# Operands moved from SBUF to PSUM, queries split in two float32r halves, and a node update without splitting, in a two-layer graph network

## The edit

The MLP's third layer writes the copy that VectorE splits to PSUM (ps_h3) and not to SBUF. The projection also writes its queries as a high and a low float32r half (q_split); spreading them is two float32r products, where it was one in float32. ScalarE writes the exponentials twice, to PSUM (ps_exp, in the bank of the spread queries) for VectorE's product and to m for the sums, and computes the places. Spreading waits for the weighted values. The gathered rows have four buffers, not three. The node update multiplies by Wf in float32, adds bf by a product with a row of ones, and drops the split of r1T and of Wf; the last node tile, to which no edge belongs, is updated first, and the others come two steps earlier.

```diff
@@ build_project
+        ps_h3 = ps_r
...
+                after(sync, q_lo_ready, t + 1)
+                sync.dma_start(dram["q_split_t"][t, :, 0:HD], q_hi[:, j, :].bitcast(F32)).then_inc(out_q[j], 16)
+                sync.dma_start(dram["q_split_t"][t, :, HD:2 * HD], q_lo[:, j, :].bitcast(F32)).then_inc(out_q[j], 16)
...
+            def round_q(i, n):
+                t, j = 4 * i + n, n % 2
+                dve.wait_ge(q_ready, t + 1)
+                dve.tensor_copy(q_hi[:, j, :], q_out[:, j, :]).then_inc(q_hi_ready, 1)
+
+            def split_q(i, n):
+                t, j = 4 * i + n, n % 2
+                dve.wait_ge(q_hi_ready, t + 1)
+                dve.tensor_tensor(q_lo[:, j, :], q_out[:, j, :], q_hi[:, j, :].bitcast(F32), ALU.subtract).then_inc(q_lo_ready, 1)
...
-            software_pipeline(dve, tiles, 4, [(1, scales), (3, add_residual), (4, subtract_high), (6, add_bias), (0, moments)])
+            software_pipeline(dve, tiles, 4, [(1, scales), (3, add_residual), (6, add_bias), (4, subtract_high), (6, round_q),
+                                              (0, moments), (6, split_q)])
...
-                dve.tensor_tensor(parts[g % 4][HID:P, :], h3[HID:P, g % 2, :], parts[g % 4][HID:P, :].bitcast(F32),
+                dve.tensor_tensor(parts[g % 4][HID:P, :], ps_h3[g % 2][HID:P, :], parts[g % 4][HID:P, :].bitcast(F32),
...
-                act.activation(h3[HID:P, g % 2, :], ps_third[g % 2][HID:P, :], ACT.Silu,
+                act.activation(ps_h3[g % 2][HID:P, :], ps_third[g % 2][HID:P, :], ACT.Silu,
@@ build_attention
+    order = [node_tiles - 1, *range(node_tiles - 1)]
...
-        windows_done = min(2 * ((t + 1) * P + SLACK) / w["nodes_per_window"], blocks)
-        starts.append(max(math.ceil(windows_done) + 8, starts[-1] + 4 if starts else 0))
+        windows_done = min(2 * (t * P + SLACK) / w["nodes_per_window"], blocks)
+        starts.append(max(math.ceil(windows_done) + 6, starts[-1] + 4 if starts else 0))
...
-        rows = s.sb("rows", [P, 3, U, 2 * HD])
+        rows = s.sb("rows", [P, 4, U, 2 * HD])
...
+        ps_exp = [ps_q[:, b, 0, 0:U * H] for b in range(2)]
...
-                after(pool, msg_ready, k - 2)
+                after(pool, msg_ready, k - 3)
...
-                dve.tensor_scalar(place[:, 0:t], record[:, k % 4, 0:t, 0], w["src_base"][:, v:v + 1], None,
-                                  ALU.subtract).then_inc(place_ready, 1)
...
-                                  rows[:, k % 3, 0:t, HD:2 * HD].rearrange("p u (h d) -> p u h d", h=H),
-                                  m[:, b, 0:t, HD:AW].unsqueeze(3).to_broadcast([P, t, H, DK]),
+                                  rows[:, k % 4, 0:t, HD:2 * HD].rearrange("p u (h d) -> p u h d", h=H),
+                                  ps_exp[b][:, 0:t * H].rearrange("p (u h) -> p u h", h=H).unsqueeze(3).to_broadcast([P, t, H, DK]),
                                   ALU.mult).then_inc(msg_ready, 1)
...
-            def subtract_high(t):
-                dve.wait_ge(hi_ready, t + 1)
-                after(dve, multiplied2, t)
-                dve.tensor_tensor(r1T_lo[:, :, :], r1T[:, :, :], r1T_hi[:, :, :].bitcast(F32),
-                                  ALU.subtract).then_inc(lo_ready, 1)
...
-                dve.tensor_tensor(dense[:, :], ps_back, w["bf"][:, :], ALU.add).then_inc(dense_ready, 1)
-                dve.wait_ge(dense_ready, t + 1)
-                dve.scalar_tensor_tensor(out=w["xh"][:, t, :], in0=dense[:, :], scalar=0.0, in1=w["xh"][:, t, :],
+                dve.scalar_tensor_tensor(out=w["xh"][:, order[t], :], in0=ps_back, scalar=0.0, in1=w["xh"][:, order[t], :],
                                          op0=ALU.max, op1=ALU.add).then_inc(x2_ready, 1)
...
-                timetable(steps, [(3, on_block, score_edges), (4, on_tile, subtract_high), (6, on_tile, add_residual),
-                                  (0, on_block, find_near), (1, on_tile, normalise_sums), (7, on_tile, scales), (2, {0: 0}, split_wf),
-                                  (3, on_block, weigh_values)])
+                timetable(steps, [(6, on_tile, scales), (3, on_block, score_edges), (0, on_block, find_near),
+                                  (5, on_tile, add_residual), (1, on_tile, normalise_sums), (3, on_block, weigh_values)])
...
+            def find_place(k):
+                t, v = size(k), k // 2
+                if k == 0:
+                    act.wait_ge(minus_ready, 1)
+                act.wait_ge(record_in[k % 4], 16 * (k // 4 + 1))
+                after(act, same_ready, k - 1)
+                act.activation(place[:, k % 2, 0:t], record[:, k % 4, 0:t, 0], ACT.Identity,
+                               bias=minus_base[:, v:v + 1]).then_inc(place_ready, 1)
...
                 act.wait_ge(score_ready, k + 1)
+                act.activation(ps_exp[k % 2][:, 0:t * H], score[:, k % 2, 0:t * H],
+                               ACT.Exp, scale=float(DK) ** -0.5).then_inc(exp_ready, 1)
                 after(act, summed, k - 1)
                 act.activation(m[:, k % 2, 0:t, HD:AW], score[:, k % 2, 0:t * H].rearrange("p (u h) -> p u h", h=H),
-                               ACT.Exp, scale=float(DK) ** -0.5).then_inc(exp_ready, 1)
+                               ACT.Exp, scale=float(DK) ** -0.5).then_inc(weight_ready, 1)
...
-                after(pe, prod_ready, k - 1)
+                after(pe, msg_ready, k - 1)
                 for u in range(size(k)):
-                    pe.matmul(ps_q[:, k % 2, u, :], near_t[:, k % 2, u * P:(u + 1) * P], q_window[:, v % 3, :],
-                              start=True, stop=True).then_inc(spread, 1)
+                    places = near_t[:, k % 2, u * P:(u + 1) * P]
+                    pe.matmul(ps_q[:, k % 2, u, :], places, q_window[:, v % 3, 0:HD].bitcast(F32R), start=True, stop=False)
+                    pe.matmul(ps_q[:, k % 2, u, :], places, q_window[:, v % 3, HD:2 * HD].bitcast(F32R),
+                              start=False, stop=True).then_inc(spread, 1)
...
+                pe.matmul(ps_back, ones[:, :], w["bf"][0:1, :], start=True, stop=False)
                 for c in range(4):
-                    pe.matmul(ps_back, r1T_hi[:, c, :], w["wf_hi"][:, c, :], start=(c == 0), stop=False)
-                    pe.matmul(ps_back, r1T_hi[:, c, :], w["wf_lo"][:, c, :], start=False, stop=False)
-                    last = pe.matmul(ps_back, r1T_lo[:, c, :], w["wf_hi"][:, c, :], start=False, stop=(c == 3))
+                    last = pe.matmul(ps_back, r1T[:, c, :], w["wf"][:, c, :], start=False, stop=(c == 3))
```

More of the change, by code:

```diff
@@ L325, in build_project @@
         q_out = s.sb("q_out", [P, 2, HD])
+        q_hi = s.sb("q_hi", [P, 2, HD], F32R)
+        q_lo = s.sb("q_lo", [P, 2, HD], F32R)
         kv_out = s.sb("kv_out", [P, 2, 2 * HD])
@@ L351, in build_project @@
         out_q = [s.cleared_sem(f"out_q{j}") for j in range(2)]
+        q_hi_ready, q_lo_ready = s.cleared_sem("q_hi_ready"), s.cleared_sem("q_lo_ready")
         out_kv = [s.cleared_sem(f"out_kv{j}") for j in range(2)]
@@ L418, in _ @@
             for j in range(2):
-                sync.wait_ge(out_q[j], 16 * tiles // 2)
+                sync.wait_ge(out_q[j], 48 * tiles // 2)
                 sync.wait_ge(out_kv[j], 16 * tiles // 2)
@@ L536, in add_bias @@
                 dve.wait_ge(multiplied, t + 1)
-                after(dve, out_q[j], 16 * (2 * i + n // 2))
+                after(dve, out_q[j], 48 * (2 * i + n // 2))
                 dve.tensor_tensor(q_out[:, j, :], ps_q[j][:, :], w["bqkv"][:, 0:HD], ALU.add).then_inc(q_ready, 1)
@@ L722, in build_attention @@
     node_tiles = n_rows // P
-    done_at = [min(-(-((t + 1) * P + SLACK) // w["nodes_per_window"]), tiles // W) for t in range(node_tiles)]
+    order = [node_tiles - 1, *range(node_tiles - 1)]
+    done_at = [0] + [min(-(-((t + 1) * P + SLACK) // w["nodes_per_window"]), tiles // W) for t in range(node_tiles - 1)]
     starts = []
     for t in range(node_tiles):
-        windows_done = min(2 * ((t + 1) * P + SLACK) / w["nodes_per_window"], blocks)
-        starts.append(max(math.ceil(windows_done) + 8, starts[-1] + 4 if starts else 0))
+        windows_done = min(2 * (t * P + SLACK) / w["nodes_per_window"], blocks)
+        starts.append(max(math.ceil(windows_done) + 6, starts[-1] + 4 if starts else 0))
     steps = starts[-1] + 10
@@ L741, in landed @@
     def landed(k):
-        return 16 * sum(size(b) for b in range(k % 3, k + 1, 3))
+        return 16 * sum(size(b) for b in range(k % 4, k + 1, 4))
     with ExitStack() as ctx:
@@ L758, in build_attention @@
         record = s.sb("record", [P, 4, U, 2], I32)
[L759 to L762, removed]
+        place = s.sb("place", [P, 2, U])
         with ExitStack() as shared:
@@ L776, in build_attention @@
         r1T = s.sb("r1T", [P, 4, P])
[L777 to L780, removed]
+        hT = s.sb("hT", [P, D])
+        ones = s.sb("ones", [1, P])
+        minus_base = s.sb("minus_base", [P, tiles // W])
```

(101 more changed lines are left out.)

32 lines of the change are left out of this document (5 added, 27 removed).

## The program it belongs to

```python
h = relu(layernorm(x))
# layer 0, attention with 8 heads of 32; receivers = src, senders = dst
K, Q, V = h @ Wk + bk, h @ Wq + bq, h @ Wv + bv
att = exp(sum(Q[receivers] * K[senders]) / sqrt(32))        # per edge and head
att = att / segment_sum(att, receivers)[receivers]
agg = zeros.at[receivers].add(att[:, :, None] * V[senders])
out = relu(relu(relu(agg) @ Wa + ba) @ Wf + bf)
x = x + h + out
# layer 1, messages
h = relu(layernorm(x))
x0, x1 = lin_irreps(h, W_up0, W_up1)
w = mlp(edge_attr_8)                    # 8 -> 64 -> 64 -> 64 -> 512, silu between
m = products of w, x0[src], x1[src] and edge_attr_4
x = x + h + lin_irreps(segment_sum(m, dst), W_out0, W_out1) / 10
```

## Where the time went without the edit

| | us |
|---|---|
| time, median of 3 runs (4148.17 to 4161.65) | 4152.64 |
| the profiled execution: its time, its span | 4155.03, 4153.4 |
| busy in the span: PE, DVE, ACT, POOL | 3629.9, 3069.4, 1608.4, 2723.3 |
| L632, POOL scatters records, x784: busy, idle before | 822.6, 345.9 |
| L897, POOL gathers kv rows, x784: busy, idle before | 867.8, 268.9 |
| L908, POOL adds to att_sum, 104 of 112 (from 1300 us on): busy | 106.9 |
| L1606, POOL, first gather of the messages: waits for its indices | 90.0 |
| L1205 to L1207, PE, layer 2 of the update, one product: mean | 0.456, 0.407, 0.406 |
| L965, DVE, places of a block of 4 tiles: mean | 0.264 |
| L1019, L1025, L1027, DVE, update of a node tile: mean of each | 0.685, 0.682, 0.696 |
| granted TensorE clock, mean, share of full speed | 0.958 |

### Its profile

The page is one execution under the profiler, slowest core; times in us unless marked ns, Lnnn a source line. Parts: engine busy times, 40 slices in busy tenths (PEclk is TensorE's granted clock), DMA queues, the critical chain, the costliest instruction groups (busy, mean ns, idle before and its releaser), DMA issues. The chain is left out here.

```text
span 4153.4 us, 78906 instructions
## 1 busy us (share of the span) xinstructions
PE 3629.9 (87%) x22092; PEld 3076.5 (74%) x22092; DVE 3069.4 (74%) x7437; ACT 1608.4 (39%) x3250; POOL 2723.3 (66%) x2597
## 2 busy tenths in 40 slices
PE   8669987777648998989988977999999999999977
PEld 7437864444336777777777766999999999999976
DVE  8886632222248888888888856999999999999953
ACT  0002346666513444444444432333333333333347
POOL 0777777777767787777777824666666666666620
PEclk7799999999979999999999987999999999999999
DMA  1119943333247777777777735888888888888868
GB/s 47 43 27 261 294 128 101 99 100 101 87 123 207 206 209 203 203 208 208 207 207 206 203 94 177 218 218 218 218 217 219 216 218 217 217 217 217 217 186 288
DMA packets 373073, 752.64 MB, mean 181 GB/s; under 512 B 107411, under 2 KB 167507, under 8 KB 372549
## 3 DMA queue, kind: packets, MB, share of 16 engines
q0 software_dynamic: 182784, 485.87, 45.2%
q1 hardware_dynamic: 173988, 241.25, 19.0%
q10 hardware_dynamic: 15904, 20.63, 1.4%
HBM read 535.84 MB, written 211.66 MB: 180 GB/s over the span
## 5 line engine op out<-in xcount | busy, mean ns | idle before, releaser
L1606 POOL DMA_INDIRECT ms_node<-s_tab,ms_lane_send x784 | 801.3, 1022 | 626.6 <-DVE ms_prods L1733 477.4
L632 POOL DMA_INDIRECT record<-w_record,w_spot x784 | 822.6, 1049 | 345.9 <-issue 236.0
L897 POOL DMA_INDIRECT at_rows<-kv_tab,at_record x784 | 867.8, 1107 | 268.9 <-issue 234.3
L1849 PEld LDWEIGHTS ms_ps_m<-ms_near_y,ms_prods 128*128 128x128 f32 x6272 | 795.9, 191 | 45.3
L1849 PE MATMUL ms_ps_m<-ms_near_y,ms_prods 128*128 128x96 f32 x6272 | 814.7, 273 | 0.0
L1765 ACT ACTIVATE ms_dot<-ms_node,ms_lane_y 128x128 f32<-128x128 f32 x784 | 313.5, 400 | 947.5 <-DVE ms_dot L1711 919.0
L1728 DVE TENSOR_TENSOR ms_prods<-ms_ps_w,ms_node 128x384 f32<-128x384 f32 x784 | 427.8, 546 | 0.0
L1180 PE MATMUL at_ps_b<-at_m,at_near 128*128 128x264 f32 x1568 | 404.9, 400 | 11.3 <-DVE at_m L989 9.8
L1171 PE MATMUL at_ps_q<-at_q_window,at_near_t 128*128 128x256 f32 x1568 | 384.2, 386 | 17.1 <-DVE at_rows L978 15.9
L1726 DVE TENSOR_TENSOR ms_prods<-ms_ps_w,ms_node 128x256 f32<-128x256 f32 x784 | 327.8, 418 | 69.8 <-PE ms_ps_m L1849 68.3
L1828 PE MATMUL ms_ps_w<-w_mlp_hi,ms_h_parts 128*128 128x512 f32 x784 | 344.7, 440 | 24.0 <-DMA ms_h_parts<-parts 23.7
(11 more groups left out here) (197 smaller groups left out, 7209.1 us busy)
## 6 DMA issues: line engine op xcount, KB each, us to landing
msg_sum<-ms_sums POOLq DMA_DIRECT2D x112, 512.0 KB, 6.5
ms_h_parts<-parts SPq DMA_DIRECT2D x196, 256.0 KB
msg_sum<-w_zeros SPq DMA_DIRECT2D x50, 512.0 KB
ou_tot<-msg_sum SPq DMA_DIRECT2D x50, 512.0 KB, 5.3
parts<-pj_hT_hi SPq DMA_DIRECT2D x98, 256.0 KB, 2.1
parts<-pj_hT_lo SPq DMA_DIRECT2D x98, 256.0 KB, 2.1
att_sum<-at_window_sums POOLq DMA_DIRECT2D x112, 132.0 KB
at_q_window<-q_tab SPq DMA_DIRECT2D x112, 128.0 KB, 3.8
```

What stands on the lines that cost most here:

```text
L632: pool.indirect_dma_start(dram["record"], bass.IndirectOffsetOnAxis(ap=w["spot"][:, t:t + 1], axis=0), w["record"][:, t, :], None).then_in ...
L897: pool.indirect_dma_start(rows[:, k % 3, u, :], None, dram["kv_tab"], bass.IndirectOffsetOnAxis(ap=record[:, k % 4, u, 1:2], axis=0)).then ...
L1606: pool.indirect_dma_start(node[:, n, :, :].rearrange("p m c -> p (m c)"), None, dram["s_tab"], bass.IndirectOffsetOnAxis(ap=lane_send[:, k ...
L1849: return pe.matmul(ps_m[b][:, bass.ds(offset + first, PAD + SPAN)], prods[:, k % 4, product, :], places, start=False, stop=(k % W == W - 1 ...
```

## Timing with the edit

Slower: a run takes 1.6% more time than it did.

The changed kernel takes 4219.66 us (median of 4 runs, 4217.38 to 4227.39) where the kernel before took 4156.37 us beside it: a ratio of 1.0157, interval 1.0134 to 1.0181. It is 1.6% slower, clear of the noise, and outside the predicted range.

| us | before | after | difference |
|---|---|---|---|
| first gather of the attention | 1185.7 | 1152.1 | -33.6 |
| from there to the last gather | 1235.8 | 1351.4 | +115.6 |
| from there to the first gather of the messages | 103.2 | 94.5 | -8.7 |
| from there to the end | 1628.7 | 1627.7 | -1.0 |

What follows compares the result with a forecast made beforehand. The prediction took GpSimd's queue of gathers to bound the attention, and its scatters to end the MLP's stage. Gains of 75 + 15 + 25 = 115 us were to take 4152.64 to about 4040 us, range 3985 to 4100.

Steps and rivals of the forecast that it cites:

- shorter gathers: Attention: operands moved to PSUM save up to 0.15 us on each of 784 gathers, 115 us; two thirds, 75 us, counted.
- the end of the attention: End of the attention: one node tile fewer waits for the last window, a gain of about 15 us.
- the MLP's stage: Before the attention: some 420 GpSimd scatters gain 0.12 us each, 50 us; 25 us counted, as MLP and projection limit it.
- the next bound: Attention: TensorE, busy 361.31 of 400 us, comes next after GpSimd; cheaper spreading, dearer second layer, so little lighter.
- stays off the path: Attention: VectorE loses about 1.1 us per window and does not bind.
- strongest way to the other side: Attention: spreading's new wait and VectorE's waits for ScalarE form one chain, 0.5 us more per 112 windows: 4210 us; slower 0.05.

## Looking back

### Why the prediction was wrong

The prediction was 4040 us, a gain of 115 us: 75 us from shorter gathers, 15 us at the end of the attention, 25 us in the MLP's stage. The kernel took 4219.66 us, 1.0157 times the time before (interval 1.0134 to 1.0181).

**The main cause is one wait.** The change puts the exponentials in the PSUM place of the spread queries. So TensorE may refill that place only when VectorE has weighed the values by them, and not, as before, when it has multiplied queries and keys. With spreading after the product again (and the exponentials read from SBUF) the changed kernel took 4076.59 us; with the wait alone put back into that, 4217.03 us: 140 us by one line. The wait alone added to the kernel before made it 4238.35 us from 4152.42, 86 us more. In the changed kernel TensorE stood 171.8 of 1000 us at the spreading for the weighted values; with the wait undone it stood 3.6 us, for the product. TensorE's granted clock was also lower in the changed kernel (0.93 against 0.97 of full speed from 1600 to 2000 us), but that is not needed for the loss: with the wait alone added to the kernel before, the clock from 1300 to 2300 us stayed at 0.98.

**Why a wait costs so much.** Before, TensorE could spread, transpose and turn a node tile ahead while VectorE finished its block: the product comes early in VectorE's list, the weighting last. With the wait TensorE's step starts when VectorE's ends, and VectorE's ends only after ScalarE's exponentials. In the changed kernel these stand in ScalarE's list behind the copy of hT (h turned), for which TensorE works last in its step. In the kernel before the copy of hT stands behind them, and with the wait alone added there ScalarE stood 478.6 of 1000 us (349.9 without it) at the copy of the transposed near, which precedes them in the list. In the changed kernel VectorE, busy 278.88 of 400 us and thus far from full, waits at three places of each node tile: 126.9 us of 1000 for exponentials, 101.2 for places, 48.9 for layer 2. So, as these waits read, the ring runs at the sum of the three engines' pieces. That is why each piece seemed to be the cause while the wait was there: taking hT and s_out behind the exponentials gave back 118 us, leaving out the bias product and a quarter of layer 2 gave back 148 us, though that work is only 100 us. With the wait undone, taking hT and s_out behind changed nothing (4079.45 us against 4076.59).

**The gathers got shorter, as predicted, and nothing came of it.** The prediction's step was: GpSimd binds, a gather beside a product of two SBUF operands takes 1.71 us and not 0.96, so moving one operand to PSUM shortens them. It does: the mean over all gathers fell from 1.107 to 0.984 us, 0.123 us for each of 784, 96 us of GpSimd's time. The Trainium skill (SBUF — State Buffer, section Who interferes with whom) says that a VectorE instruction with two SBUF inputs contends with a GpSimd instruction that reads SBUF; the trace agrees, by gathers of 1.33 us (3 tiles) and 1.58 us (4 tiles) in the mean beside that product against 0.96 us beside the same product with an operand in PSUM. But these 96 us became idle time, since GpSimd waited for the ring: 202.6 us before the additions of window sums (from 1300 to 2700 us) where it was 9.7. With the wait in place, exponentials in PSUM or in SBUF come to the same (4219.66 and 4217.03 us).

**The step that failed** is the next bound. The prediction took it from busy shares: TensorE at 361.31 of 400 us comes next, VectorE gets lighter and "stays off the path". So the new wait stood in its sum at nothing, and the stretch of the attention's gathers, which should have become 75 us shorter, became 115.6 us longer (1235.8 to 1351.4 us), 1.03 us for each of 112 windows. It named the new wait as its strongest way to the other side, with 0.5 us per window and 4210 us, but gave slower a chance of 0.05 only. That 4210 us is close to what came is luck: the ring cost twice as much per window, and some 42 us of it were paid by the shorter stages before and after the gathers. What it left undone was to write down one step, with the order of each list: who may start when, and after whom.

**The other terms held.** The prediction's step for the stage before was that GpSimd's scatters end it, and that shorter ones gain 25 us. The attention began 33.6 us earlier, as the scatters beside the MLP fell from 1.11 to 0.97 us and ended at 1116 us, where they ended at 1173; then the MLP bound, whose last split ended at 1142 us (1127 before; the projection's last split ended 11 us later than before). The end after the last gather is 8.7 us shorter (15 predicted). With the wait undone 77 us of the predicted 115 came: 33 us before the attention, 27 us in the stretch of its gathers and 17 us behind it, with gathers hardly shorter (1.097 us in the mean). Which part of the change gave the 27 us was not tried.

**What stays open.** The exponentials in PSUM without the wait were not tried, and nothing here shows what the shorter gathers are worth with the ring open. They lie in 32 columns of the spread queries, which the next spreading into that place overwrites, so there the wait is needed; and the tiles of the attention take all eight banks, though the one of the window sums has 248 columns free. The Trainium skill (PSUM — Partial Sum Buffer, section PSUM bank collisions raise a hardware error) says that two engines must not touch one bank in the same partitions at once. By that a place in those columns would need a wait, too; no run here shows it.

### What to carry to other kernels

When a change puts data into a buffer that another engine refills, ask what that buffer's release now waits for: a place that is free of cost in space may turn two engines that ran a step apart into a ring. Busy shares don't show it; write one step of every engine's list with its waits, and look for the path that comes back to its start. When several small edits each give back nearly the whole loss, suspect a ring, and find the one wait that closes it by putting that alone into the old kernel.

### What the runs showed of the hardware

Which VectorE instruction lengthens a gather of GpSimd can be read from the timeline: mean gather by the VectorE instruction that was running when it began (the later one where two overlap), 1300 to 2300 us, worked out from the starts and durations there; small groups are left out.

| VectorE instruction at the gather's start | before: gathers, mean us | after |
|---|---|---|
| values by exponentials, both SBUF (4 tiles; 3 tiles) | 66, 1.581; 53, 1.330 | |
| values (SBUF) by exponentials (PSUM) | | 81, 0.964 |
| comparison of iota and places, both SBUF | 87, 1.181 | 37, 1.124 |
| subtraction of r1T and its high part, both SBUF | 16, 1.214 | |
| product of queries (PSUM) and keys (SBUF) | 91, 0.974 | 110, 0.976 |
| sum of that product, one SBUF operand | 131, 0.992 | 84, 0.967 |
| batch statistics, one SBUF operand | 32, 0.961 | 16, 0.961 |
| none | 76, 0.962 | 200, 0.977 |

It is the second operand in SBUF, not VectorE's being busy. VectorE's own time did not change by it: 1.219 us for the product of 4 tiles from SBUF, 1.218 us with an operand in PSUM.
